# First-pass blocks and a sixth output block turned by VectorE's squares and GpSimd's copies, and two output blocks run side by side

## What was changed

All eight spectrum blocks and output blocks 0 to 5 are now turned by VectorE's squares and GpSimd's copies; TensorE turns output blocks 6 and 7 alone. Squares of spectrum block b are made ahead of unit 50+3b, and its rounded and low parts ahead of unit 56+3b; the spectrum has four landing places in place of two. So that the spectrum blocks are needed later, output blocks 0 and 1 run side by side over units 64 to 79: spectrum block j is first needed in unit 64+2j. The host lays the rows of the matrix out to match, and the PSUM banks are dealt anew.

```diff
-MOVED = 5
-EARLY = range(3, 6)
+MOVED = 6
+PAIR = 2
+SPREAD = 3
+TRIP = 6
...
         def bank(b):
-            return b if b < WIDE else 0 if b % 2 else WIDE
+            if b >= BLOCKS:
+                return (0, 2, 3)[b % BLOCKS % 3]
+            return 1 if b == BLOCKS - 1 else b
...
         def last_unit(b):
-            return HEAD - 1 if b < WIDE else (b + 1) * PER_BLOCK - 1
+            if b < WIDE:
+                return HEAD - 1
+            return PHASE + PAIR * PER_BLOCK - 1 if b == BLOCKS else (b + 1) * PER_BLOCK - 1
-        def turned_after(b):
-            if b == WIDE:
-                return PHASE - WIDE - 1
-            return HEAD + 2 * b if b < WIDE else (b + 1) * PER_BLOCK
+        def turned_after(g):
+            return PHASE + PAIR * PER_BLOCK + SPREAD * g if g < PAIR else (BLOCKS + g + 1) * PER_BLOCK
...
         def early_squares(b):
-            return x_raw[:, (MOVED + b - EARLY.start) * W:(MOVED + b - EARLY.start + 1) * W]
+            return sums[:, b % 2] if b % T < 2 else rows[:, b % 2].rearrange("p m c -> p (m c)")
-        def early_landed(b, m):
-            return landed[:, b % 2].rearrange("p (q m c) -> p m q c", m=T, c=Q)[:, m]
+        def early_landed(b):
+            return landed[:, b % 2] if b % T < 2 else x_raw[:, (MOVED + b % 2) * W:(MOVED + b % 2 + 1) * W]
         def squares_due(u):
-            return [b for b in EARLY if HEAD + 2 + 2 * (b - EARLY.start) == u]
+            return [b for b in range(BLOCKS) if HEAD + 2 + SPREAD * b == u]
         def early_due(u):
-            return [b for b in EARLY if HEAD + 10 + 4 * (b - EARLY.start) == u]
+            return [b for b in range(BLOCKS) if HEAD + 2 + TRIP + SPREAD * b == u]
...
             def move_spectra(b):
-                pool.wait_ge(spectra_ready, b - EARLY.start + 1)
-                if b >= EARLY.start + 2:
-                    pool.wait_ge(moved_lo_ready, b - EARLY.start - 1)
+                pool.wait_ge(spectra_ready, b + 1)
+                if b >= T:
+                    pool.wait_ge(moved_lo_ready, b - T + 1)
                 for a in range(T):
                     for q in range(T):
-                        nc.gpsimd.dma_start(landed[a * Q:(a + 1) * Q, b % 2, q * C:(q + 1) * C],
-                                            early_squares(b)[q * Q:(q + 1) * Q, a * C:(a + 1) * C]).then_inc(spectra_landed[b % 2], 16)
+                        nc.gpsimd.dma_start(early_landed(b)[a * Q:(a + 1) * Q, q * C:(q + 1) * C],
+                                            early_squares(b)[q * Q:(q + 1) * Q, a * C:(a + 1) * C]).then_inc(spectra_landed[b % T], 16)
...
-            def take_sums(b):       # ScalarE: PSUM to SBUF for TensorE's turn
-            def round_y(b):         # ScalarE: hi part out of the turned PSUM
-            def low_y(b):           # VectorE: lo part out of the turned PSUM
...
             def turn_spectra(b):
-                dve.wait_ge(lo_used, HEAD)
-                dve.wait_ge(x_lo_ready, len(X_ENDS) - 1)
-                nc.vector.transpose(early_squares(b), ps_acc[:, b]).then_inc(spectra_ready, 1)
+                dve.wait_ge(lo_used, last_unit(b) + 1)
+                if b >= T:
+                    dve.wait_ge(spectra_landed[b % T], 16 * T * T)
+                nc.vector.transpose(early_squares(b), ps_acc[:, bank(b)]).then_inc(spectra_ready, 1)
...
             def operands(u, i):
+                if PHASE <= u < PHASE + PAIR * PER_BLOCK:
+                    k, g = divmod((u - PHASE) * T + i, PAIR)
+                    return ps_acc[:, bank(BLOCKS + g)], k, y_hi, y_lo
...
             def unit(u):
-                if b == BLOCKS and q in EARLY:
-                    pe.wait_ge(moved_lo_ready, q - EARLY.start + 1)
-                elif b == BLOCKS:
-                    pe.wait_ge(y_lo_ready, turns(q))
+                if u >= PHASE and b < BLOCKS + PAIR and (u - PHASE) % PAIR == 0:
+                    pe.wait_ge(moved_lo_ready, (u - PHASE) // PAIR + 1)
...
             for u in range(UNITS - 1):
                 unit(u)
-                for b in due(u, 0):
-                    turn(b)
+                for g in due(u, 0):     # now g = 6 alone
+                    turn(g)
```

More of the change, by code:

```diff
@@ L94, in build @@
         lo_used = sem("lo_used")
-        sums_ready = sem("sums_ready")
         turned = sem("turned")
-        y_hi_ready = sem("y_hi_ready")
-        y_lo_ready = sem("y_lo_ready")
         eps_ready = sem("eps_ready")
@@ L102, in build @@
         spectra_ready = sem("spectra_ready")
-        spectra_landed = [sem(f"spectra_landed{i}") for i in range(2)]
+        spectra_landed = [sem(f"spectra_landed{i}") for i in range(T)]
         moved_hi_ready = sem("moved_hi_ready")
@@ L180, in bank @@
         def bank(b):
-            return b if b < WIDE else 0 if b % 2 else WIDE
+            if b >= BLOCKS:
+                return (0, 2, 3)[b % BLOCKS % 3]
+            return 1 if b == BLOCKS - 1 else b
         def late_bank(m):
-            return ps_acc[:, 1 if m == T // 2 else 3, :C]
+            return ps_acc[:, 1 if m == T // 2 else 6, :C]
         def second_bank():
-            return ps_acc[:, 2, :HALF]
+            return ps_acc[:, 4, :HALF]
         def late_tiles(h):
@@ L196, in last_unit @@
         def last_unit(b):
-            return HEAD - 1 if b < WIDE else (b + 1) * PER_BLOCK - 1
-        def turned_after(b):
-            if b == WIDE:
-                return PHASE - WIDE - 1
-            return HEAD + 2 * b if b < WIDE else (b + 1) * PER_BLOCK
[L206 to L212, removed]
-        def early_squares(b):
-            return x_raw[:, (MOVED + b - EARLY.start) * W:(MOVED + b - EARLY.start + 1) * W]
@@ L222, in squares_due, with early_tile @@
+        def early_landed(b):
+            return landed[:, b % 2] if b % T < 2 else x_raw[:, (MOVED + b % 2) * W:(MOVED + b % 2 + 1) * W]
+        def early_tile(b, m):
+            return early_landed(b).rearrange("p (q m c) -> p m q c", m=T, c=Q)[:, m]
         def squares_due(u):
-            return [b for b in EARLY if HEAD + 2 + 2 * (b - EARLY.start) == u]
+            return [b for b in range(BLOCKS) if HEAD + 2 + SPREAD * b == u]
         def early_due(u):
-            return [b for b in EARLY if HEAD + 10 + 4 * (b - EARLY.start) == u]
+            return [b for b in range(BLOCKS) if HEAD + 2 + TRIP + SPREAD * b == u]
@@ L230, in due, with moved_due @@
+        def moved_due(u, lag):
+            return [g for g in range(MOVED) if turned_after(g) + lag == u]
         def due(u, lag):
[L232 to L240, removed]
+            return [g for g in range(MOVED, BLOCKS - 1) if turned_after(g) + lag == u]
@@ L242, in stores_at @@
         def stores_at(u):
-            return moved_due(u, BACK + SPLIT + RAW - 1) + [b - BLOCKS for b in due(u, SPLIT + RAW + 2) if b >= BLOCKS + MOVED]
+            return moved_due(u, BACK + SPLIT + RAW - 1)
         block = ctx.enter_context(nc.Block())
@@ L253, in load_x_turned @@
             def load_x_turned():
-                sp.wait_ge(moved_lo_ready, len(EARLY))
+                sp.wait_ge(moved_lo_ready, BLOCKS)
                 sp.dma_start(x_raw[:, MOVED * W:], x_turned[:, MOVED * W:]).then_inc(x_turned_loaded, 16)
@@ L291, in _ @@
                         .then_inc(t_loaded, 16)
+            store(BLOCKS - 3)
             store(BLOCKS - 2)
@@ L313, in round_unit @@
                         .then_inc(hi_ready, 1)
-            def take_sums(b):
[L317 to L320, removed]
-            def round_y(b):
[L324 to L330, removed]
             def round_moved_y(b):
-                act.wait_ge(spectra_landed[b % 2], 16 * T * T * ((b - EARLY.start) // 2 + 1))
+                act.wait_ge(spectra_landed[b % T], 16 * T * T * (b // T + 1))
+                if b == 0:
+                    act.wait_ge(coef_ready, 1)
                 for m in range(T):
@@ L337, in round_moved_y @@
                     y = nc.scalar.activation(y_hi[:, k * C:(k + 1) * C].rearrange("p (q c) -> p q c", c=Q),
-                                             early_landed(b, m), ACT.Copy, scale=coef[:, k:k + 1])
+                                             early_tile(b, m), ACT.Copy, scale=coef[:, k:k + 1])
                 y.then_inc(moved_hi_ready, 1)
@@ L384, in _ @@
             for u in range(UNITS):
[L385 to L393, removed]
+                for g in due(u, SPLIT + 1):
+                    take_std(g)
                 for g in moved_due(u, BACK + 2):
@@ L429, in move_spectra @@
             def move_spectra(b):
-                pool.wait_ge(spectra_ready, b - EARLY.start + 1)
-                if b >= EARLY.start + 2:
-                    pool.wait_ge(moved_lo_ready, b - EARLY.start - 1)
+                pool.wait_ge(spectra_ready, b + 1)
+                if b >= T:
+                    pool.wait_ge(moved_lo_ready, b - T + 1)
                 for a in range(T):
                     for q in range(T):
```

(72 more changed lines are left out.)

## What the kernel has to compute

```python
# x: (4096, 128), adj: (4096, 4096), evals: (4096,), t: (1,), all float32
x_spec = jnp.einsum('nk,nc->kc', adj, x)
coefs  = jnp.exp(-evals * clip(t[0], 1e-8))[:, None]
y      = coefs * x_spec
out    = layernorm(x + jnp.einsum('nk,kc->nc', adj, y), axis=-1, eps=1e-5)
```

## Where the time went without the edit

| | |
|---|---|
| time, median of 3 | 369.45 us (369.42 to 369.72) |
| profiled execution, its time / its span | 368.54 / 366.5 us |
| TensorE busy | 359.0 us (98%) |
| VectorE busy | 328.9 us (90%) |
| ScalarE busy | 276.1 us (75%) |
| GpSimd busy | 63.4 us (17%) |
| moved by DMA | 141.60 MB, mean 386 GB/s |

### Profiler output for the unedited kernel

One profiled execution on the slowest core, in us unless ns is written; L12 is line 12 of the kernel. 1 busy time (PEld: TensorE's weight loads), 2 busy tenths in 40 slices (PEclk: granted clock), 3 DMA queues, 4 the chain that ended last, 5 costly groups with the idle time before them and its releaser, 6 DMA issues.

```text
span 366.5 us, 4452 instructions
## 1 busy us (share of the span) xinstructions
PE 359.0 (98%) x1596; PEld 295.4 (81%) x1596; DVE 328.9 (90%) x312; ACT 276.1 (75%) x241; POOL 63.4 (17%) x134
## 2 busy tenths in 40 slices
PE   8899999999999999999999999999999999999995
PEld 6688788888888888888888888888888888888884
DVE  3899889899888997999989988999898998999994
ACT  4887778788687877897887776886967868688741
POOL 0000000000000005918000170703408062000000
PEclk9999999999999999999999999999999999999999
DMA  7999999999999999999999999999999999999910
GB/s 247 415 410 411 422 421 411 420 423 419 419 424 418 424 419 415 382 383 397 390 418 408 417 394 402 387 397 419 385 416 397 406 412 385 424 425 419 406 45 29
DMA packets 27445, 141.60 MB, mean 386 GB/s; under 512 B 4896, under 2 KB 7584, under 8 KB 12576
## 3 DMA queue, kind: packets, MB, share of 16 engines
q1 hardware_dynamic: 23184, 139.16, 94.1%
q0 software_dynamic: 4096, 2.11, 2.2%
q10 hardware_dynamic: 144, 0.07, 0.1%
HBM read 137.12 MB, written 2.10 MB: 380 GB/s over the span
## 4 chain that ended last, share of the span: by engine, by line
PE 87%; DMA 7%; SPq 2%; DVE 2%; ACT 1%; issue 1%; ACTq 0%
PE ps_acc L755 29%; PE ps_acc L766 29%; PE ps_acc L758 28%; DMA raw<-in_a_wide 7%; SPq L283 2%; PE ps_turn L709 1%; DVE a_lo L457 1%; PE ps_acc L716 1%; ACT a_hi L312 1%; SPq L251 0%; DVE stat L563 0%; DVE x_lo L449 0%; DVE mean_var L610 0%; DVE sums L558 0%; ACT rows L379 0%
## 5 line engine op out<-in xcount | busy, mean ns | idle before, releaser
L457 DVE TENSOR_TENSOR a_lo<-raw,a_hi 128x2048 fp32r<-128x2048 f32 (+2 forms) x162 | 291.9, 1838 | 27.6 <-ACT a_hi L312 26.0
L312 ACT ACTIVATE a_hi<-raw 128x2048 fp32r<-128x2048 f32 (+2 forms) x162 | 248.1, 1556 | 57.2 <-DMA raw<-in_a_wide 29.9
L755 PE MATMUL ps_acc<-a_hi,x_hi 128*128 128x512 f32 x256 | 101.3, 396 | 2.1 <-ACT a_hi L312 2.0
L758 PE MATMUL ps_acc<-a_hi,x_lo 128*128 128x512 f32 x256 | 100.2, 391 | 0.0
L755 PE MATMUL ps_acc<-a_hi,y_hi 128*128 128x512 f32 x252 | 98.3, 390 | 0.0
L758 PE MATMUL ps_acc<-a_hi,y_lo 128*128 128x512 f32 x252 | 98.1, 389 | 0.0
L766 PE MATMUL ps_acc<-a_lo,x_hi 128*128 128x512 f32 x256 | 69.0, 390 | 0.0
L766 PE MATMUL ps_acc<-a_lo,y_hi 128*128 128x512 f32 x252 | 67.5, 390 | 0.0
L755 PEld LDWEIGHTS ps_acc<-a_hi,x_hi 128*128 128x128 f32 x256 | 48.3, 189 | 14.3 <-issue 2.8
L766 PEld LDWEIGHTS ps_acc<-a_lo,x_hi 128*128 128x128 f32 x256 | 48.0, 188 | 10.5 <-DVE a_lo L457 0.6
L758 PEld LDWEIGHTS ps_acc<-a_hi,x_lo 128*128 128x128 f32 x256 | 48.4, 189 | 9.7
(11 more groups left out here) (51 smaller groups left out, 74.1 us busy)
## 6 DMA issues: line engine op xcount, KB each, us to landing
raw<-in_a_rows SPq DMA_DIRECT2D x64, 1024.0 KB, 9.4
raw<-in_a_wide SPq DMA_DIRECT2D x36, 1024.0 KB, 12.1
raw<-in_a_cols SPq DMA_DIRECT2D x16, 1024.0 KB, 10.6
raw<-in_a_wide SPq DMA_DIRECT2D x22, 512.0 KB, 12.5
out<-rows SPq DMA_DIRECT2D x7, 256.0 KB, 9.9
landed<-sums POOLq DMA_DIRECT2D x80, 16.0 KB, 6.0
raw<-in_a_wide SPq DMA_DIRECT2D x4, 256.0 KB, 3.6
x_raw<-in_x SPq DMA_DIRECT2D x2, 512.0 KB, 12.8
```

The costliest lines, as they stand in the source:

```text
L312: nc.scalar.activation(a_hi[:, u % SPLIT, span(u, h)], raw[:, u % RAW, span(u, h)], ACT.Copy)\
L457: nc.vector.tensor_tensor(a_lo[:, u % SPLIT, span(u, h)], raw[:, u % RAW, span(u, h)], a_hi[:, u % SPLIT, span(u, h)].bitcast(F32), ALU.su ...
L755: nc.tensor.matmul(acc, side_hi[:, tile], part, start=k == 0, stop=False)
L758: mm = nc.tensor.matmul(acc, side_lo[:, tile], part, start=False, stop=False)
```

## Forecast, written ahead of the run

The prediction took TensorE to bound the kernel where the change acts: 369.45 less 2.9 us for six removed transpose groups gives 366.5, and 0.4 us allowed for stalls gives 366.9 us, range 366.2 to 368.7.

## Measured

The kernel now needs 2.7% more time.

The changed kernel takes 379.84 us (median of 4, 379.57 to 380.09), the kernel before 369.48 us beside it: the ratio is 1.0269, 95% interval 1.0246 to 1.0291 (the two medians by themselves give 1.028). The profiled execution of the changed kernel has a span of 378.1 us against 366.5.

The account below looks back on a forecast made before the run.

Parts of the forecast that it names:

- The gain: On TensorE, six groups of four identity transposes between units removed, 0.49 us each, 2.9 us in all.
- eight groups ahead of the tail: Count of transpose groups left on TensorE ahead of the tail; the change was to remove six of them.
- what the change adds lies on engines with room: Added work on VectorE, GpSimd and ScalarE fits; ScalarE can wait some 2 to 3 us more before TensorE notices.
- 0.4 us for stalls: Allowance for TensorE stalls, given with output blocks 5 and 6 treated together at the end: 0.4 us.
- VectorE's cycle: VectorE's work per three units in the spectrum stretch: 8.35 us against 8.16 us of TensorE.
- GpSimd's issue: GpSimd issues 32 copies in 15.78 us, 7.9 us a block, just inside 8.16.
- The estimate of one round trip: Spectrum block from squares to landing: 0.7 + 7.9 + 6.9 = 15.5 us against six units, 16.3 us.
- The rival that was named: Copies land nearer 11 us; TensorE stalls about 1 us at four later pair inputs and the tail: 371 us; slower 0.08.
- 2 us of work against 2.4 us spare: At the end, VectorE treating output blocks 5 and 6 together adds about 2 us where some 2.4 are spare.
- VectorE's load: VectorE falls behind 0.19 us a block, 1.5 us over eight, against a lead of about 4 us.

## Afterwards

### Why the prediction was wrong

**The gain was right.** The prediction took 0.49 us for each of six groups of TensorE's transposes, 2.9 us. In the trace after the change the units at these places end 2.72 us apart in place of 3.21, and the six give 2.9 us. (It spoke of eight groups ahead of the tail; there were seven. The sum does not hang on it.) Only this part of the forecast held; the direction of the whole did not: 379.84 us against a forecast of 366.9.

**The step that failed: that what the change adds lies on engines with room, with 0.4 us for stalls.** It counted VectorE, ScalarE and GpSimd. Those sums held: VectorE's cycle was 8.25 us where 8.35 were predicted, GpSimd's issue 7.8 to 8.0 us a block. What the copies take from the DMA engines was not counted. The page of the kernel before had shown that these were full, busy 9 in tenths in all slices but the first and the last two:

```profile
DMA  7999999999999999999999999999999999999910
```

From 100 to 130 us, where only loads ran, they moved 420 GB/s.

**The main cause is DMA time, shared by the matrix's loads and the copies.** TensorE needs 385 GB/s of matrix. With the copies of one block planned every 8.16 us the loads fell from 420 to 341 GB/s, and the copies themselves came in 9.7 us apart in place of 8.16. TensorE stalled for 10.0 us in units 59 to 74; 1.7 us of that is a stretch at the lower clock behind the longest stall. ScalarE, which works in order, was held at each spectrum block until the copies landed, and the rounding of the next unit of the matrix with it. With the bytes of the loads halved over units 54 to 79 and all else as in the changed kernel, it took 369.92 us in place of 379.84: 9.9 us come back, and TensorE waits for nothing in that stretch. The copies' median landing fell from 6.7 and 8.9 us to 3.2 and 3.1, while a packet of theirs took 33 ns before and 31 after: they had been waiting, not moving slowly.

The Trainium skill, in "DMA: Bandwidth & Descriptors", section "Queues, rings and completion order", says that each DMA engine takes turns between the queues that have work, a packet at a time. The traces agree with that in size. They record 32 packets of the copies a block on each of the 16 engines, half of 1024 bytes and half of 4, mean 33 ns, and loads' packets of 8192 bytes, 349 ns. If each packet of the copies waits for one of the loads, a block takes 32 x (349 + 33) = 12.2 us, an estimate; the first two blocks landed 12.0 us apart, and in the kernel before with 64 copies more that nothing needs the blocks landed 10.2 to 11.7 us apart. With the loads halved a load's packet took 199 ns, and the same sum gives 7.4 us, inside the 8.16; with thirteen copies a block it gives 26 x (347 + 37) = 10.0 us, where 8.8 to 10.3 were measured. That it is turns of single packets, and no other way of sharing, no run shows.

**The estimate of one round trip.** The prediction added the issue of a block, 7.9 us, and a median landing of 6.9 us and set 15.5 us against 16.3. The first block took 16.0 us from its squares to its landing, the second 19.8, the third 21.2: this queue did not keep up, so each block began behind the one before. A median landing leaves that out. The trace of the kernel before had it: of 32 copies issued in 15.8 us the longest took 11.1 us to land, and its two blocks landed 11.4 us apart. With seven units for the round trip in place of six the kernel took 376.85 us, 3.0 us less, with 7.0 us of stalls left: a later deadline buys about one unit once, and the rate stays.

**The rival that was named came closest.** The prediction's way to the slower side was late landings, with 3 us too much a round trip and 371 us in all, at a chance of 0.08. Late landings did hold up ScalarE, as it said; the size was off, 10.0 us of stalls where it took some 4. It priced each block as late by the same 3 us, while the lateness grew from block to block; it had no term for the clock; and two of the four stalls, 4.0 us, came in units 59 and 62, before TensorE needs any spectrum block. It also let one fact pass: fewer copies don't cure it. With the same bytes in four large copies a block the kernel took 377.08 us; the wait for the copies vanished and ScalarE waited 25.7 us for the matrix. With thirteen copies a block it took 377.07 us, and ScalarE waited for both, 10.8 us for copies and 14.5 for the matrix.

**The second pass and the tail.** Of the 2.8 us of stalls in units 93 to 100 and the 0.9 us in unit 124 the sum had only the 0.4. The 0.9 us comes right behind the stretch in which VectorE treats output blocks 5 and 6 together (351 to 361 us); that was foreseen, with 2 us of work against 2.4 us spare, and judged too kindly. The 2.8 us are as large with the halved loads, so they are not the DMA time of the first stretch. They fall where VectorE and ScalarE treat output blocks 0, 1 and 2, which came 21.8 us apart before and come 10.2 and 15.2 us apart now. With four large copies a block, four units between the first two in place of three changed nothing (376.82 against 377.08 us), with the third still eight units behind the first. Which distance they need stays open.

**VectorE's load** was the other rival. It is out: it did the same work in the run with halved loads, and the stalls were gone.

What the change would be worth without the DMA's share can be read from that run: 2.9 us gained less 2.8 and 0.9 lost again in the second pass leaves nothing, and the run with halved loads measured a ratio of 1.0007 (0.9995 to 1.0019) to the kernel before.

### What to carry to other kernels

Where the loads keep the DMA queues full, a copy inside SBUF is not free work for an idle engine: count it in load time (here 2.6 to 2.8 bytes of loading lost for each byte copied) and set it against the spare rate, alone minus needed, over the same stretch. A queue with a regular customer is judged by how far apart the blocks come out and not by the median landing of one copy. And when one wait is cured, ask which one stands behind it: here fewer copies turned a wait for copies into a wait for loads at nearly the same time.

### What was not expected of the hardware

The loss of load rate followed the bytes copied and not the number of packets: 3580 packets of the copies' queue for 1.84 MB left the loads 22.16 MB in 65 us, 897 packets for the same bytes left them 22.43 MB. A packet of 1024 bytes took 54 ns there and one of 4096 bytes 194 ns, so fewer and larger ones took nearly the same time.

TensorE around its longest stall, and two stretches of the changed kernel, where the granted clock is the last figure but two:

```profile
216.72 1.07 PE L712 MATMUL ps_acc<-a_lo,y_hi 128*128 128x512 f32 x4
219.77 0.48 PE L701 MATMUL ps_acc<-a_hi,y_hi 128*128 128x512 f32 x1 [1.99 <-ACT a_hi L306]
...
150.00:215.00 65.00, 60.81 (x261) 48.06 (x260) 56.98 (x52) 44.12 (x45) 55.26 (x113) 1.00 1.03 370
215.00:235.00 20.00, 18.01 (x73) 14.46 (x72) 15.81 (x15) 15.78 (x16) 0.00 (x0) 0.91 0.98 369
```

After TensorE had nothing to do from 217.8 to 219.8 us, its next eight products took 0.43 to 0.48 us each in place of 0.23, and the clock granted over 215 to 235 us was 0.91: for a part of that stretch it ran at the lower of its two levels, 1.2 in place of 2.4 GHz. The chain of waits counts 3.47 us for the eight, where eight products at full clock take 1.81: that is 1.7 us of the 3.8 us lost in unit 74. So a wait of two microseconds cost nearly as much again.
